# Reordering a filler product and a down projection in the last state-space step of a one-core fused block

## The diff under test

In the last step (`not more`) TensorE and ScalarE take the unit of place 0 ahead of the value transposes and their copies; in all other steps the order stays. The last unit's down projection, which stood behind the whole step, is issued in the last step ahead of the FFN input's transposes and the router product. VectorE's order is not changed.

```diff
# tensor(pe)
         def step(t, q, more, more2):
+            if not more:
+                shared(t, 0)
             left_at_chunk_end(t)
-            shared(t, 0)
+            if more:
+                shared(t, 0)
             chunk_updates(t)
...
             if more2:
                 pe.wait_ge(s_bt, t + 3)
                 projection_in(t + 2, 2)
+            if not more:
+                shared_down(2 * UN - 1)
             ffn_input_transposed(t)
             if more2:
                 pe.wait_ge(s_pos, t + 3)
...
# scalar(act)
         def step(t, q, more, more2):
+            if not more:
+                shared(t, 0)
             left_at_chunk_end(t)
-            shared(t, 0)
+            if more:
+                shared(t, 0)
             chunk_updates(t)
...
# the TensorE block
             for t in range(1, NT):
                 B.step(*flags(t))
-            B.shared_down(2 * UN - 1)
```

More of the change, by code:

```diff
@@ L1339, in tensor @@
         return pieces(input_transposed=input_transposed, projection_in=projection_in, input_evicted=input_evicted,
-                      projection_x=projection_x, time_steps=time_steps, pairs=pairs, offset_out=offset_out, step=step,
-                      shared_down=shared_down)
+                      projection_x=projection_x, time_steps=time_steps, pairs=pairs, offset_out=offset_out, step=step)
     def scalar(act):
```

## The program it belongs to

```python
def _forward(x, W_in, ...):                      # state-space layer
    xc = silu(causal_conv(x @ W_in[:, :C])); z = (x @ W_in)[:, C:]
    dt, Bm, Cm = projections(xc)
    def step(state, inp):
        x_t, dt_t, dec_t, B_t, C_t = inp
        state = state * dec_t[..., None] + (dt_t * x_t)[..., None] * B_t[:, None, None, :]
        return state, jnp.einsum('bhdn,bn->bhd', state, C_t)
    _, ys = jax.lax.scan(step, state0, xs)
    y = (moveaxis(ys, 0, 1) + xh * D_skip).reshape(b, L, D_INNER) * silu(z)
    return layernorm(y) @ W_out

def _L0_ffn_ref(x, gate_w, ..., sw1, sw3, sw2):  # on the normalised rows
    logits = flat @ gate_w                        # router
    ...                                           # top 2 of 16 experts, capacity 160
    shared = jax.vmap(lambda w1, w3, w2: silu(flat @ w1) * (flat @ w3) @ w2)(sw1, sw3, sw2)
    out = out + shared.mean(0)
```

## The kernel as it stood

| what | value |
|---|---|
| time, median of 3 runs | 1516.64 us (1516.46 to 1516.93) |
| profiled execution: own time, span | 1517.56 us, 1515.8 us |
| TensorE busy (matmul), share of the span | 1433.6 us, 95% |
| VectorE, ScalarE, GpSimd busy | 707.8, 384.4, 278.3 us |
| granted TensorE clock (1.00 is full), 830 to 836 us | 0.99 |
| the same, 836 to 840 us | 0.62 |
| the same, 840 to 844 us | 0.53 |
| the same, 844 to 848 us and 848 to 857 us | 1.00, 1.00 |
| the same, 893 to 899 us | 1.00 |
| last unit's gating multiply on VectorE, end | 894.16 us |
| transposes of the last FFN input on TensorE, start | 893.12 us |
| first expert-stage product after the barrier, start | 901.01 us |

### Its profile

One profiled execution on the slowest core, in us unless ns is written; L12 is line 12 of the kernel. 1 busy time (PEld: TensorE's weight loads), 2 busy tenths in 40 slices (PEclk: granted clock), 3 DMA queues, 4 the chain that ended last, 5 costly groups with the idle time before them and its releaser, 6 DMA issues. The chain is left out here.

```text
span 1515.8 us, 21042 instructions
## 1 busy us (share of the span) xinstructions
PE 1433.6 (95%) x8208; PEld 1075.9 (71%) x8208; DVE 707.8 (47%) x1454; ACT 384.4 (25%) x812; POOL 278.3 (18%) x379
## 2 busy tenths in 40 slices
PE   8899999997888999999989889999999999999998
PEld 4556666675776778777767668577877878878776
DVE  0245444549888877767776434611212112121124
ACT  1111122255455344344432111001111111111110
POOL 2011111214253242515223102230000000000003
PEclk9999999998698999999999999999999999999999
DMA  9633228300100122121232239646767677576635
GB/s 369 263 137 112 112 111 308 123 1 1 43 8 8 36 70 63 57 77 50 63 126 70 84 104 391 216 173 220 275 213 289 231 259 289 196 293 246 242 131 161
DMA packets 129889, 235.75 MB, mean 156 GB/s; under 512 B 8203, under 2 KB 40971, under 8 KB 125206
## 3 DMA queue, kind: packets, MB, share of 16 engines
q1 hardware_dynamic: 121846, 214.21, 39.5%
q0 software_dynamic: 4864, 15.21, 2.9%
q10 hardware_dynamic: 3104, 5.31, 0.9%
HBM read 217.34 MB, written 18.94 MB: 156 GB/s over the span
## 5 line engine op out<-in xcount | busy, mean ns | idle before, releaser
L2275 PEld LDWEIGHTS psC<-C_hTs,C_w 128*128 128x128 f32 x1536 | 209.3, 190 | 6.7 <-issue 6.7
L2275 PE MATMUL psC<-C_hTs,C_w 128*128 128x160 f32 x1536 | 212.1, 300 | 0.0
L2481 DVE TENSOR_TENSOR C_hTs<-C_sl,psC 128x160 f32<-128x160 f32 x128 | 41.1, 321 | 208.7 <-ACT C_sl L2351 208.7
L1094 PE MATMUL psAB<-arena,w_in_a 128*128 128x128 f32 x768 | 111.4, 283 | 6.1 <-ACT arena L1366 6.1
L2283 PE MATMUL psC<-C_w,C_hTs 128*128 128x512 f32 x256 | 114.1, 598 | 0.9 <-DVE C_hTs L2481 0.8
L1094 PEld LDWEIGHTS psAB<-arena,w_in_a 128*128 128x128 f32 x768 | 100.2, 198 | 9.6 <-ACT arena L1451 5.3
L2351 ACT ACTIVATE C_sl<-psC 128x160 f32<-128x160 f32 x128 | 38.8, 303 | 266.1 <-PE psC L2275 194.0
L2204 POOL DMA_INDIRECT C_gathered<-expert_rows,C_slot_i x16 | 16.7, 1046 | 477.5 <-DMA expert_rows<-C_gathered 472.9
L341 PEld LDWEIGHTS psAB<-arena 128*128 128x128 f32 x768 | 88.1, 192 | 14.1 <-issue 7.1
L341 PE MATMUL psAB<-arena 128*128 128x128 f32 x768 | 92.6, 278 | 2.1 <-ACT arena L522 1.5
L2283 PEld LDWEIGHTS psC<-C_w,C_hTs 128*128 128x128 f32 x256 | 47.3, 190 | 55.6 <-issue 54.6
(11 more groups left out here) (281 smaller groups left out, 2373.5 us busy)
## 6 DMA issues: line engine op xcount, KB each, us to landing
C_w<-in_ew SPq DMA_DIRECT2D x48, 1024.0 KB, 9.3
C_w<-in_ew SPq DMA_DIRECT2D x16, 2048.0 KB, 10.8
arena<-in_sw SPq DMA_DIRECT2D x96, 256.0 KB, 3.4
arena<-in_ctxT SPq DMA_DIRECT2D x16, 1024.0 KB, 7.0
arena<-in_ctx SPq DMA_DIRECT2D x16, 1024.0 KB, 6.8
w_in_a<-in_ew SPq DMA_DIRECT2D x16, 1024.0 KB, 7.1
C_w<-in_sw SPq DMA_DIRECT2D x8, 1024.0 KB, 16.2
C_w<-in_sw SPq DMA_DIRECT2D x3, 2048.0 KB, 13.6
```

Of the source, the lines that this page charges most:

```text
L1094: mm = nc.tensor.matmul(ps[:, banks[j], a * P:(a + 1) * P], w_in[k][:, m * P:(m + 1) * P], xmT[:, k, :], start=(k == 0), stop=(k == KD - 1))
L2275: mm = nc.tensor.matmul(ps[:, 2 + m % 3, a * CAP:(a + 1) * CAP], w_of(q, a, k, m), xsT[q][:, k, :], start=(k == 0), stop=(k == KD - 1))
L2481: nc.vector.tensor_tensor(eT[q][:, m, :], sl[m % 2][:, 0:CAP], ps[:, 2 + m % 3, CAP:2 * CAP], ALU.mult).then_inc(s_e, 1)
```

## Measured

Run time stayed within half a per cent, down by 0.23%.

The changed kernel takes 1513.34 us (median of 20 executions, 1511.62 to 1515.57) against 1516.9 us (20 executions, 1515.94 to 1518.98): a ratio of 0.9977, 95% interval 0.997 to 0.9984. That is 3.56 us less, clear of the spread, and less than the 5.6 us that were forecast. The profiled execution took 1511.92 us, with a span of 1510.2 us.

The account below looks back on a forecast made before the run. TensorE was taken to bound the last step, except where it waits. Chunk updates 5.1 us earlier plus about 0.5 us at the step's end made 5.6 us: 1516.64 - 5.6 = 1511.0 us, range 1509.6 to 1512.9 us.

Parts of the forecast that it names:

- 5.1 us from the moved unit: Last step's start: with place 0's unit ahead of the transposes, chunk updates start near 842.7 us instead of 847.82 us.
- the covered wait: Last step's start: TensorE's 3.98 us idle for GpSimd's chunk-end values goes; transposes start near 841.3 us without a wait.
- the unit at full clock: Unit of place 0, last step: old length 6.46 us less 1.10 us that the low clock cost, 5.36 us.
- The second, smaller term: Last step's end: down projection ahead of transposes and router, addition beside them; stage ends near 898.55, not 899.04 us: about 0.5 us.
- The margin for the clock: Expert stage's start: its own first products can gain or lose about a microsecond by the clock.
- six down projections at 1.10 us each: Dense work behind the router's short products: low clock takes back 6.6 us, ending at 1517.6 us; slower had chance 0.02.

## Looking back

### Why the prediction was wrong in size

The prediction said: 5.1 us from the moved unit, 0.5 us from the moved down projection, 5.6 us in all, so 1511.0 us, at most 1512.9 us. The kernel came to 1513.34 us against 1516.9 us, 3.56 us faster (ratio 0.9977, interval 0.997 to 0.9984). The direction and the covered wait were right; what the clock would do was not, and with it the size. Of the 2.34 us between 1511.0 and 1513.34 us some 2.0 us are gain that did not come, and some 0.3 us the starting point: the kernel before took 1516.64 us in three executions and 1516.9 us in twenty.

- **What was right: the wait is covered.** TensorE had idled 3.98 us at the start of the last step until GpSimd delivered the chunk-end values. In the changed kernel the shared-expert unit of place 0 (one down and two up projections) fills that time and the transposes start behind it without a wait. With the unit's move alone the kernel took 1514.06 us against 1517.37 us (ratio 0.9973), and the stretch from the seventh step's logits to the eighth's chunk updates fell from 11.97 to 8.39 us. What followed shifted as a whole: 614.79 us of expert stage before, 614.83 us after.
- **The step that failed: the unit at full clock.** The prediction took the unit's old length of 6.46 us and subtracted 1.10 us for the low clock, as if the low clock belonged to the wait and would go with it: 5.36 us. It took 6.96 us, in the changed kernel's two traces and with the unit's move alone. The granted clock fell to 0.50 over the unit, with no wait longer than 0.68 us in the 18 us ahead of it. The overestimate is 6.96 - 5.36 = 1.60 us, nearly all of the 5.6 - 3.84 = 1.76 us that the stage gave less than forecast.
- **Where the low clock came from.** With products of 256 and 128 columns, whose result nobody reads, put into the short waits around the seventh step's router product, the unit took 5.27 to 5.28 us at a clock of 1.00 in three traces of three, near the forecast 5.36 us (two of them with another filler ahead of the seventh step's last unit, which left its low stretch as it was). With all three fillers the kernel took 1509.92 us where the changed kernel took 1513.89 us on the same chip; with the two beside the router alone the trace shows the short unit, but the median of 1512.87 us is no better than the changed kernel's, so that in other executions two may not be enough. So the thin stretch ahead, in which TensorE waits 0.68 us, does a router product of 16 columns and waits 0.26 us again, brought the fall over the moved unit. In the kernel before, the clock fell 1.1 us after the logits copy, in the three traces with the moved unit and open waits 0.6 to 1.1 us after it, so the long wait most likely did not bring the fall there either; that kernel with only the short waits filled was not run. Of the low clock's cost the change gave back little: before, the transposes and the down projection behind the wait took 0.85 + 1.10 = 1.95 us longer than at full clock; after, the unit takes 6.96 - 5.28 = 1.68 us longer. The Trainium skill, page "TensorE: Matmul & The Clock Gate", section "What's actually happening", says that the gate sets the rate by how busy TensorE has been recently. The traces agree for these two waits: 0.50 over the unit with them open, 1.00 with them filled.
- **The second, smaller term.** 0.5 us were forecast for the down projection ahead of the router; the changed kernel's stretch shrank by 0.26 us, in its second trace by 0.44 us, and with this part alone by 0.23 us. TensorE's order ran as forecast (2.55 us from the transposes' start to the logits' end), but from the last work of the stage to the expert stage's first product 2.19 us passed instead of 1.97 us (2.01 us in its second trace).
- **The margin for the clock.** The range allowed about a microsecond for the clock at the expert stage's start and none for the moved unit; the fall there alone was 1.6 us, and the upper bound of 1512.9 us was missed by 0.4 us. The one case that the prediction priced at a low clock, six down projections at 1.10 us each behind the router's short products, was to end at 1517.6 us and had a chance of 0.02. A fall behind the router's products did come, but over the one moved unit, where it cost 1.68 us of the gain.

The main cause of the measured 3.56 us is thus the covered wait: 3.58 us in the trace, where 5.1 us were forecast because the clock was taken to recover with the wait.

### What to carry to other kernels

When filler work is moved into a wait, price it at the clock that the stretch ahead will leave behind, not at full speed: a low clock next to a wait need not be the wait's. See at which microsecond the clock fell and what TensorE did before; here that was 1.3 us into the wait, and in the changed kernel 1.1 us into dense work, both times after a stretch of short waits and thin products. And compare two traces between events that bracket the change, since the spans of two executions can differ by microseconds ahead of it: here 1.80 us of a 5.6 us difference.

### What the runs showed of the hardware

- The granted clock went down under dense work: in the changed kernel it fell 1.1 us after the moved unit's first product began, at 835.2 us, and came back at 838.6 us with the same work still going on. In its second trace it fell 0.7 us after that product's start, and with the unit's move alone 0.6 us.
- Waits of 0.68 and 0.26 us around a router product of 16 columns were enough to matter: with them filled, the same unit ran in 5.28 instead of 6.96 us.
- The wait of 0.63 us ahead of the seventh step's last unit was not enough by itself: filled, the clock fell all the same, and the down projection behind it took 3.47 us as before. What brings that earlier fall stays open; a variance product of one column per weight load (1.84 us) stands ahead of it.
